# The order of a memory stage's tail, a second PSUM slot for search pairs, and a last stage in one pass

### What is the reference?

```python
x = x + s * g                                  # layer 0: s the memory's output, g = silu(experts)
xn = _layernorm(x, axis=-1)
...
q = x @ Wq.T + bq;  k = x @ Wk.T + bk;  v = x @ Wv.T + bv
att = softmax(einsum('nqd,nkd->nqk', qm, km))
att_out = einsum('nqk,nkd->nqd', att + batch_pos, vm)
att_block = layer_normalize(att_out @ Wo.T + bo + x)
s = layer_normalize((att_block @ W1.T + b1) @ W2.T + b2 + att_block)
...
h = gelu(_ternary_linear(xn, w_up));  g = silu(_ternary_linear(h, w_down))
x = x + s * g
```

### What was edited?

Three things change.

1. The tail's order. `tail_order` now reads the kind of the next piece from a string of 115 letters, so each stream keeps its own order, and only their merging differs.
2. The searches have two PSUM slots. Even ones keep banks 2 and 3; odd ones use banks 4 and 5, which are also those of the q, k and v products (PA and PB). A search waits for the reduction two before it. An odd one also waits until the chain's last state and the key and value copies have left those banks, and the q product of group 3 waits for the last odd search ahead of it. SyncE's list now follows the tail's order: each table load behind the bias product that frees its slot, each store of a group's biases behind that group, and group 3's values ahead of its parts.
3. The last stage has no loop. All four groups go through each step, with buffers for four groups; four arrays share the memory of others (abT with attT, y2 with y, s2 with ab, res with attc). The PSUM banks are dealt anew (two per group). GpSimd's first sums no longer wait for the loads of the constants, only its later steps do.

The core of the diff (the loop bodies of the last stage are written out without the loop; their instructions are the same for each group):

```diff
+TAIL = ("cgbccgccgcpggcgggccbgppcgggppbgbpgppgpggcggppbgpbgggbbbcbgpg"
+        "pbgcgpgbggppbcgcppgcgpcgpgccpgpbpgpggggpbpgpbpggppbpbbb")
...
 def tail_order():
...
-        chain += [[(f"out{8+k}", NG - 2)] if k < 3 else [], [("chain", NG - 1, 1, k)]]
-    chain = [a + b for a, b in zip(chain[::2], chain[1::2])] + [[(f"out{k}", NG - 1)] for k in range(11)]
+        chain += [(f"out{8+k}", NG - 2)] if k < 3 else []
+        chain.append(("chain", NG - 1, 1, k))
+    chain += [(f"out{k}", NG - 1) for k in range(11)]
...
-    for n, pieces in enumerate(chain):
-        order += pieces
-        take(gates, 1)
-        take(biases, n * 5 // 8 - (n - 1) * 5 // 8)
-        take(gates, min(1 if n else 2, max(len(gates) - len(GATES), 0)))
-        take(peaks, 1 if n else 0)
-    while gates or biases or peaks:
-        take(gates, 1)
-        take(biases, 1)
-        take(peaks, 2)
...
+    pieces = dict(c=iter(chain), g=iter(gates), b=iter(biases), p=iter(peaks))
+    return [("tail",)] + [next(pieces[kind]) for kind in TAIL]
...
-    GATE, BIAS, PEAK = banks[0], banks[6], ps[:, 2:4, :]
+    GATE, BIAS, PEAK = banks[0], banks[6], (ps[:, 2:4, :], ps[:, 4:6, :])
...
-        for n in range(SLOTS, SLOTS + GT):
-            load_toeplitz(n)
-        store_parts(3)
-        store_values(3)
-        for n in range(SLOTS + GT, NT):
-            load_toeplitz(n)
-        for g in range(NG):
-            store_biased(g)
+        for piece, *at in ORDER[ORDER.index(("tail",)):]:
+            if (piece, *at) == ("out10", NG - 1):
+                store_values(NG - 1)
+                store_parts(NG - 1)
+            elif piece == "bias":
+                g, i = at
+                if g * GT + i + SLOTS < NT:
+                    load_toeplitz(g * GT + i + SLOTS)
+                if i == GT - 1:
+                    store_biased(g)
...
+                if g == NG - 1:
+                    at_out9 = ORDER.index(("out9", g))
+                    hold(pe, held, *dve_m.at(f"pk{max(n for n in range(1, PEAKS, 2) if ORDER.index(('peak', n)) < at_out9)}"))
...
-            else:
-                pe.wait_ge(*dve_m.at(f"pk{n-1}"))
+            if n >= 2:
+                pe.wait_ge(*dve_m.at(f"pk{n-2}"))
+            if n % 2:
+                last = NG - 1 if ORDER.index(("peak", n)) > ORDER.index(("out10", NG - 1)) else NG - 2
+                hold(pe, held, *dve_m.at(f"ss{NG-1}.3"))
+                hold(pe, held, *act_m.at(f"k{last}"))
+                hold(pe, held, *dve_m.at(f"v{last}"))
...
-                ins = mm(PEAK[:, half_, :], keep["qb"][0][0:ROWS, f * P:(f + 1) * P], keep["kb"][0][0:ROWS, k0:k0 + 512], start=True, stop=True)
+                ins = mm(PEAK[n % 2][:, half_, :], keep["qb"][0][0:ROWS, f * P:(f + 1) * P], keep["kb"][0][0:ROWS, k0:k0 + 512], start=True, stop=True)
...
-            v.tensor_reduce(keep["mxp"][:, 0, f, pair:pair + 1], PEAK.rearrange("p a t -> p (a t)"), AX.X, ALU.max).then_inc(*dve_m.ends(f"pk{n}"))
+            v.tensor_reduce(keep["mxp"][:, 0, f, pair:pair + 1], PEAK[n % 2].rearrange("p a t -> p (a t)"), AX.X, ALU.max).then_inc(*dve_m.ends(f"pk{n}"))
...
-    R4, GR = range(GT), range(2)
-    NTURN = NG // 2
+    R4, GR = range(GT), range(NG)
...
-    attc = sb("attc", [P, 2, GT, D], F32)
...
+    attc = sb("attc", [P, NG, GT, D], F32)
...
+    abT, y2, s2, res = attT, y, ab, attc
...
-    att_bank, proj_bank, turn_bank, hidden_bank = banks[0:2], banks[2:4], banks[4:6], banks[6:8]
+    att_bank, proj_bank = banks[0::2], banks[1::2]
+    turn_bank, hidden_bank = att_bank, att_bank
...
-        pool.sem_inc(pool_s.sem, pool_s.credit())
+        pool.wait_ge(keep["biased_loaded"], 16)
+        for q in GR:
+
+            p_.tensor_tensor(attc[:, q].rearrange("p t d -> p (t d)"),
+                             keep["att"][:, slice((q * GT + 1) * NC, ((q + 1) * GT + 1) * NC), :].rearrange("p n d -> p (n d)"),
+                             keep["biased_all"][:, slice(q * GT, (q + 1) * GT), :].rearrange("p t d -> p (t d)"), ALU.add).then_inc(*pool_s.ends(f"attc{q}"))
         pool.wait_ge(loaded, 16 * len(loads))
...
-        with pool.Fori(0, NTURN) as m:
-            for q in GR:
-
-                hold(pool, held, pe_s.sem, pe_s.before(f"attT{q}", m))
-                p_.tensor_tensor(attc[:, q].rearrange("p t d -> p (t d)"),
-                                 keep["att"][:, bass.ds(m * (2 * GT * NC) + (q * (GT * NC) + NC), GT * NC), :].rearrange("p n d -> p (n d)"),
-                                 keep["biased_all"][:, bass.ds(m * (2 * GT) + q * GT, GT), :].rearrange("p t d -> p (t d)"), ALU.add).then_inc(*pool_s.ends(f"attc{q}"))
-            for q in GR:
...
```

More of the change, by code:

```diff
@@ new lines, in _ @@
+        for q in GR:
+            pe.wait_ge(*pool_s.at(f"attc{q}"))
+            for i in R4:
+                ins = nc.tensor.transpose(att_bank[q][:, i * P:(i + 1) * P], attc[:, q, i, :], ident[:])
+            ins.then_inc(*pe_s.ends(f"attT{q}"))
+        for q in GR:
+            pe.wait_ge(*dve_s.at(f"attT{q}"))
+            for i in R4:
+                ins = mm(proj_bank[q][:, i * P:(i + 1) * P], attT[:, q, i * P:(i + 1) * P], w["l1"][:, 3, :], start=True, stop=True)
+            ins.then_inc(*pe_s.ends(f"wo{q}"))
@@ L1959, in _ @@
-            for q in GR:
-                own(f"sg{q}")
-                dve.wait_ge(out_stored[q], m * 16 + 16)
-                v.tensor_tensor(res[:, q], s2[:, q], keep["x1"][:, tiles(q), :], ALU.add).then_inc(*dve_s.ends(f"res{q}"))
+                dve.wait_ge(*pool_s.at(f"rstd{suffix}{q}"))
+                for i in R4:
+                    ins = v.tensor_scalar(dst[:, q, i, :], src[:, q, i, :], mv[:, q, i, 0:1], rstd[:, q, i:i + 1], ALU.subtract, ALU.mult)
+                ins.then_inc(*dve_s.ends(f"{'s2' if suffix else 'ab'}{q}"))
@@ new lines, in _ @@
+        tiles = lambda q: slice(q * GT, (q + 1) * GT)
+        for q in GR:
+            dve.wait_ge(*pe_s.at(f"attT{q}"))
+            v.tensor_copy(attT[:, q], att_bank[q][:]).then_inc(*dve_s.ends(f"attT{q}"))
+        for q in GR:
+            dve.wait_ge(*pe_s.at(f"wo{q}"))
+            dve.wait_ge(*pool_s.at(f"xb{q}"))
+            v.tensor_tensor(y[:, q].rearrange("p t d -> p (t d)"), proj_bank[q][:], xb[:, q].rearrange("p t d -> p (t d)"), ALU.add).then_inc(*dve_s.ends(f"y{q}"))
+        layer_norm(y, ab, "y", "")
@@ new lines, in _ @@
+        for q in GR:
+            dve.wait_ge(*pe_s.at(f"ff{q}"))
+            dve.wait_ge(*pool_s.at(f"abb{q}"))
+            v.tensor_tensor(y2[:, q].rearrange("p t d -> p (t d)"), proj_bank[q][:], abb[:, q].rearrange("p t d -> p (t d)"), ALU.add).then_inc(*dve_s.ends(f"y2{q}"))
+        layer_norm(y2, s2, "y2", "_")
+        for q in GR:
+            own(f"s2{q}")
+            v.tensor_tensor(s2[:, q], s2[:, q], keep["gate"][:, tiles(q), :], ALU.mult).then_inc(*dve_s.ends(f"sg{q}"))
+        for q in GR:
+            own(f"sg{q}")
+            v.tensor_tensor(res[:, q], s2[:, q], keep["x1"][:, tiles(q), :], ALU.add).then_inc(*dve_s.ends(f"res{q}"))
@@ L1965, in _ @@
     @block.scalar
     def _(act):
-        act.sem_inc(act_s.sem, act_s.credit())
         act.wait_ge(loaded, 16 * len(loads))
-        with act.Fori(0, NTURN) as m:
-            for q in GR:
-                act.wait_ge(pe_s.sem, pe_s.now(f"abT{q}", m))
-                nc.scalar.copy(abT[:, q], turn_bank[q][:]).then_inc(*act_s.ends(f"abT{q}"))
-            for q in GR:
-                act.wait_ge(pe_s.sem, pe_s.now(f"h{q}", m))
-                nc.scalar.activation(hT[:, q], hidden_bank[q][:], ACT.Identity, bias=b1c[:]).then_inc(*act_s.ends(f"h{q}"))
+        for q in GR:
+            act.wait_ge(*pe_s.at(f"abT{q}"))
+            nc.scalar.copy(abT[:, q], turn_bank[q][:]).then_inc(*act_s.ends(f"abT{q}"))
@@ L1977, in _ @@
+        for q in GR:
+            act.wait_ge(*pe_s.at(f"h{q}"))
+            nc.scalar.activation(hT[:, q], hidden_bank[q][:], ACT.Identity, bias=b1c[:]).then_inc(*act_s.ends(f"h{q}"))
     @block.gpsimd
```

155 lines of the change are left out of this document (54 added, 101 removed).

### What does the profiler show before the change?

One profiled execution on the slowest core, in us unless ns is written; L12 is line 12 of the kernel. 1 busy time (PEld: TensorE's weight loads), 2 busy tenths in 40 slices (PEclk: granted clock), 3 DMA queues, 4 the chain that ended last, 5 costly groups with the idle time before them and its releaser, 6 DMA issues. The chain is left out here.

```text
span 1265.7 us, 26288 instructions
## 1 busy us (share of the span) xinstructions
PE 1116.0 (88%) x7841; PEld 571.7 (45%) x7841; DVE 964.4 (76%) x1859; ACT 711.9 (56%) x1338; POOL 146.1 (12%) x254
## 2 busy tenths in 40 slices
PE   4899898999775767999998999999999989999843
PEld 2788787888454543233332333332333323333232
DVE  3623654646546665899997999998999979999855
ACT  1434342452212310788886888867888868888600
POOL 2221141410101101000000000000000000000052
PEclk8898998999767786899998999998999989999966
DMA  4030103022161262432243045322422421353201
GB/s 128 2 108 1 35 1 55 23 39 24 31 84 50 41 78 35 38 32 24 28 39 39 11 33 40 28 25 31 35 26 22 39 42 13 29 39 32 47 2 33
DMA packets 189167, 46.28 MB, mean 37 GB/s; under 512 B 172374, under 2 KB 185846, under 8 KB 189028
## 3 DMA queue, kind: packets, MB, share of 16 engines
q1 hardware_dynamic: 189028, 44.53, 27.9%
HBM read 37.45 MB, written 7.05 MB: 35 GB/s over the span
## 5 line engine op out<-in xcount | busy, mean ns | idle before, releaser
L1728 DVE TENSOR_REDUCE mxp<-ps 128x1 f32<-128x512 f32 x1048 | 654.9, 682 | 31.0 <-PE ps L1589 30.4
L1710 ACT ACTIVATE prob<-ps 128x512 f32<-128x512 f32 x1024 | 532.2, 603 | 118.1 <-PE ps L1610 118.0
L1652 PE MATMUL ps<-prob,vh 128*32 128x512 f32 x2048 | 275.6, 610 | 0.0
L1589 PE MATMUL ps<-kb,qb 64*128 64x512 bf16 x524 | 204.7, 391 | 7.9 <-issue 7.5
L1589 PE MATMUL ps<-ks,qs 64*128 64x512 bf16 x524 | 204.8, 391 | 0.4 <-DVE mxp L1728 0.4
L1604 PE MATMUL ps<-qs,ks 64*128 64x512 bf16 x514 | 198.8, 387 | 7.1 <-ACT prob L1710 7.1
L1609 PE MATMUL ps<-qs,ks 33*128 33x512 bf16 x514 | 196.8, 383 | 0.0
L1610 PE MATMUL ps<-qb,kb 33*128 33x512 bf16 x514 | 196.8, 383 | 0.0
L1603 PE MATMUL ps<-qb,kb 64*128 64x512 bf16 x514 | 195.6, 381 | 0.0
L1589 PEld LDWEIGHTS ps<-kb,qb 64*128 64x128 bf16 x524 | 48.8, 93 | 257.0 <-DVE mxp L1728 211.9
L1194 ACT COPY lv<-ps 128x512 f32<-128x512 f32 (+1 forms) x96 | 52.6, 550 | 77.3 <-PE ps L601 77.3
(11 more groups left out here) (277 smaller groups left out, 1354.6 us busy)
## 6 DMA issues: line engine op xcount, KB each, us to landing
qb<-qk_parts SPq DMA_DIRECT2D x162, 32.0 KB
kb<-qk_parts SPq DMA_DIRECT2D x162, 32.0 KB
qs<-qk_parts SPq DMA_DIRECT2D x162, 32.0 KB
ks<-qk_parts SPq DMA_DIRECT2D x162, 32.0 KB
toeplitz<-rel_table SPq DMA_DIRECT2D x16, 320.0 KB, 5.2
qk_parts<-qkparts SPq DMA_DIRECT2D x16, 192.0 KB, 3.0
w1e<-in_ffn_w SPq DMA_DIRECT2D x8, 176.0 KB, 2.7
w3e<-in_ffn_w SPq DMA_DIRECT2D x8, 176.0 KB, 2.7
```

What stands on the lines that cost most here:

```text
L1589: return mm(ps[:, bank, :], queries[buf][rows, f * P:(f + 1) * P], keys[buf][rows, k0:k0 + 512], start=True, stop=True)
L1652: ins = mm(ps[32 * n:32 * n + VW, OB, :], vh[:, j, kt, :], prob[:, v % RING, n, :], start=(v % HV == 0), stop=(v % HV == HV - 1))
L1710: nc.scalar.activation(prob[:, u // QUAD % RING, u % QUAD, :], ps[:, EB + (j * NU + u) % ER, :], ACT.Exp).then_inc(*act_s.ends(f"e{j}.{u}"))
L1728: return v.tensor_reduce(mxp[:, h % 2, f, k:k + 1], ps[:, bank, :], AX.X, ALU.max)
```

### How long did it take before?

| | |
|---|---|
| median of 3 runs | 1259.35 us (1257.52 to 1266.01) |
| profiled execution: its time / its span | 1267.45 us / 1265.7 us |
| TensorE, VectorE, ScalarE, GpSimd busy in the span | 1116.0 / 964.4 / 711.9 / 146.1 us |
| tail of the memory stage | 316.5 to 492.1 us |
| attention stage | 492.1 to 1199.1 us |
| last stage | 1199.1 to 1265.7 us |

### What happened to the run time?

New time over old: 0.9437, so faster.

| | before | after |
|---|---|---|
| median | 1260.68 us of 4 runs (1257.52 to 1266.01) | 1190.12 us of 4 runs (1186.20 to 1194.36) |
| profiled execution: its time / its span | 1267.45 / 1265.7 us | 1188.24 / 1186.4 us |

The ratio of the times is 0.9437, with a 95% interval from 0.9388 to 0.9486. The forecast was 1200 us, within 1184 to 1224. By the medians 70.6 us were gained, where the sum had 59.

What follows compares the result with a forecast made beforehand. The tail was taken as bound by TensorE and VectorE waiting on each other over one PSUM slot. Tail 44 us and last stage 15 less, 59 from the profiled 1267.45, gave 1208.5; 1200 for the measured median, range 1184 to 1224.

Steps and rivals of the forecast that it cites:

- the second rival's 118: Tail: VectorE bounds it wholly, higher clock nearly throughout, tail 118 us, end 18 less, kernel 1184 us; chance 0.12.
- the tail's size, 131 us: Tail: 131 us instead of 175.3, 44 less, with four fifths at the higher clock; bounds 118 and 182.
- The full-clock walk: Tail: row durations laid by hand along the new order at the higher clock, 0.2 us per hand-over, together 122.5 us.
- the share of the time at the low pace: Tail: one fifth of the time in the low order's pace, 182 us against 122.5, giving 131 us.
- VectorE as the bound: Tail: at the higher clock VectorE becomes the bound, with a lower bound of 114 us from its work and instruction gaps.
- Everything hangs on the clock.: Tail: TensorE's clock decides between 122.5 us and 182; no idle gap above 1.5 us, so mostly the higher level.
- Transfers at nothing: Tail: SyncE's table loads and group 3's values cost nothing; without cover a table would hold TensorE up to 5.2 us.
- the rival of a transfer that holds TensorE: Tail: a table or values hold TensorE, the new order doesn't help, only the end gains, 1244 us; chance 0.05.
- The odd searches' three more waits: Tail: 16 odd searches each pass three more semaphore steps on TensorE, nothing to 0.2 us each, within the hand-over room.
- The last stage: End of the kernel: one pass over four groups instead of two turns takes 15 us less, about 51 us.
- the middle of two sums: Last stage: 11.4 us less with products at the lower clock, 18.2 with both at the higher; 15 taken.
- The blocking: Last stage: GpSimd's additions delay the last group's normalisations on VectorE by 1.0 us; 5 by the exclusive lock rule.

Runs made afterwards that it cites:

- fillers: Useless matmul pairs added on TensorE where it waits in the tail: on the kernel before 1272.32 us; on the changed kernel with one PSUM slot 1220.06 us.
- late additions: Changed kernel with GpSimd's four additions of b2 in the last stage held back until VectorE has finished all 16 first normalisations; 1191.10 us, ratio 0.9430.
- half reductions: Changed kernel with VectorE reducing only the first 512 of each search's 1024 columns, all matmuls kept; 1187.30 us, ratio 0.9417.
- the one with fillers: Changed kernel with useless matmul pairs on TensorE behind the 12 up products of groups 1 to 3; 1198.39 us, ratio 0.9495.

### Why was the prediction right, and where it was not?

**The time and the side.** 1190 us lies within the range and in the forecast's own range (1190 to 1212), at its lower edge (1190.12). The sum was short by 12 us against the medians, and by 20 against the two profiled executions, of which 4 lie ahead of the tail. The tail came out nearer to the second rival's 118 than to the forecast's 131, so that the time still fell into the forecast's own range was partly luck. Of the signs, the tail's clock (0.93), the searches' waits (0.8 us), VectorE's 83% and the last stage came as written. The gates ended 33.6, 55.3, 81.4 and 107.6 us after the tail's start, the last one earlier than the 112 to 125 that were written. The sign that normalisations nowhere take 6 us failed: a row of sixteen took 7.10.

**The step that failed: the tail's size, 131 us.** It took 115.4, 116.0 and 120.5 us in three profiles, two of them below the lower bound of 118. That the second slot ends the ping-pong, and that the order ends the wait ahead of the sums, is shown by the run with one slot and the run with the old order. What moving the reading of group 3 alone gives was not tried. The prediction put all 13.7 us of that wait down to the reading; before, it stood ahead of one of the three waits, of 8.3 us. Two terms were mis-sized. The full-clock walk with 0.2 us a hand-over, 122.5 us, was already longer than the measured tail with its falls of the clock: a round of up product and Gelu takes 1.81 us, not 2.02,

```profile
378.39 0.60 ACT L1249 ACTIVATE gT<-ps 128x512 f32<-128x512 f32 x1 [1.22 <-PE ps L733]
380.20 0.60 ACT L1249 ACTIVATE gT<-ps 128x512 f32<-128x512 f32 x1 [1.22 <-PE ps L733]
```

and the end behind the fourth gate 7.8 us, not 10.2. And the share of the time at the low pace was not one fifth: a mean clock of 0.93 is 14% of the time at half speed. By the prediction's own formula that share gives 1 / (0.86/122.5 + 0.14/182) = 128 us, so 13 of the 16 us are the walk's: up to 3.4 from the 16 rounds, 2.4 from the end, and the rest not traced piece by piece. The walk had no term for the table loads, which work the other way.

**VectorE as the bound.** Wrong. With 15.7 us less to do on VectorE the tail was 2 to 7 us shorter. The 114 us worked out from its instructions lie below all three measured tails, but they are not what sets the end. The gates' backbone is what remains, with the table and the clock; that is argued and not shown.

**"Everything hangs on the clock."** Too strong. In the old tail and in the one-slot tail a clock raised by fillers changed the time by +1.8 and -6.1 us. With the second slot taken away and the order kept, the waits came back and the clock fell to 0.78: here the clock followed the waits. What the clock does by itself is seen in the first piece, the same code in two kernels: 29.6 us at 0.95, 34.7 at 0.75. The Trainium skill (TensorE: Matmul & The Clock Gate, "HAM oscillation") ties falls of the clock to idle gaps. The rows agree in the direction (0.72 with 52 us of TensorE idle in the tail, 0.93 with 18), but in these two first pieces TensorE was idle for 2.6 us at 0.95 and for 2.5 at 0.75.

**Transfers at nothing.** Wrong as a step, though harmless in the profiled execution (a wait of 0.4 us for a table). The cover was thin: 3.5 us of waiting in the profile of the run with late additions, 5.1 with half reductions. Both of these had an early first gate (29.6 and 28.6 us after the tail's start), and the wait took back what that had gained: with late additions the first piece was 4.0 us shorter than in the changed kernel's profile and the third 4.3 longer. With the old list the rival of a transfer that holds TensorE came true in part: the run was 16 us slower, 7 to 12 of them in the tail. The new list is a part of the gain.

**The odd searches' three more waits** within the room: right, 1.2 us in one wait.

**The last stage,** 15 us less: right, 15.1 in the profile and 14.9 alone, and VectorE's 33 us where 35 were expected. The early first sum, which now starts 0.1 us into the stage and not 4.7, gave 4.6 of them, as reckoned. That the middle of two sums hit so closely was partly luck, as terms off both ways cancelled. The blocking was mis-sized: 2.87 us, not 1.0, since three additions and not only the last group's run beside normalisations. And the three products took 5.37, 4.39 and 3.59 us, where the sum at the lower clock had 7.4, 6.5 and 4.2. The Trainium skill (SBUF — State Buffer, "SBUF: two separate sides") calls the port that VectorE and GpSimd share an exclusive lock, held for the whole instruction. The trace agrees: each of the three additions stretched one normalisation, by 0.96 us. The 5 us that the prediction worked out by that rule took four of them, each for a whole addition.

**The attention** as before: right, 706.7 us after 707.0.

### What carries over to other kernels?

Where two engines hand one buffer to and fro, a second buffer and an order that gives the waiting engine other work pay together: alone they gave 14 and 28 us here, together 55 to 60. When work moves forward, the queue of transfers has to be put in the same order, or a table that comes late takes a part of the gain back (7 to 12 us of the tail here). An engine that is busy for 83% of a stretch is not yet its bound: take some of its work away before building on that.

### What did the runs show that was not expected?

The same tail, instruction for instruction, ran at different clocks in kernels that differ only behind it. A window of 10 us in the run with late additions, 3.3 us after the tail's start,

```profile
320.00:330.00 10.00, 8.79 (x43) 5.09 (x42) 8.08 (x12) 6.51 (x10) 3.61 (x3) 1.00 0.02 5
```

and in the run with the old last stage, 6.3 us after its start:

```profile
320.00:330.00 10.00, 9.21 (x28) 4.64 (x28) 5.76 (x11) 3.69 (x5) 2.12 (x1) 0.62 0.38 81
```

The first gate ended 29.6 us after the tail's start in the one and 34.7 in the other. Why the clock fell in the one and not in the other stays open. Whether the spread between executions of one kernel (1186 to 1194 here) has the same source is not shown, as each kernel has one profile; over the whole of its four runs the changed kernel's mean clock was 0.944 to 0.957, and the slowest run was not the one with the lowest.

A loop's turn can cost more or less with the same loop. TensorE stopped at each of three turns of the unchanged attention, for 7.2 us in all in the changed kernel, and for 12.0 us in the one with fillers,

```profile
PE ps L1601 <- issue: 12.0, 3, 4.3
```

waiting for nothing that the profile shows, and the attention went from 706.7 to 710.8 us. What sets the price was not tried. A few us of an experiment's time can so lie in a stage that it doesn't touch; the stages are to be compared one by one.
